# First attention of a Perceiver block: two heads of a pair at once, with score matmuls on half of the rows each

**Profile.** How to read it: one execution, slowest core, us unless ns; L and a number is a source line. 1 busy time by engine, 2 the same in 40 slices (tenths; PEclk the granted TensorE clock), 3 DMA queues, 4 the chain that set the end, 5 groups by cost and what they waited for, 6 DMA issues and landing times.

```text
span 715.2 us, 11109 instructions
## 1 busy us (share of the span) xinstructions
PE 601.6 (84%) x3900; PEld 420.7 (59%) x3900; DVE 491.7 (69%) x984; ACT 377.8 (53%) x652; POOL 217.0 (30%) x204
## 2 busy tenths in 40 slices
PE   7978899999999998988978947668605888879997
PEld 5355566666666665768643312227305667679996
DVE  3435778887777784289765799999498454547765
ACT  2324566666666667364453766663933133546663
POOL 7031440799910000100000004440040010168884
PEclk9999999999999999998997977779957999899998
DMA  8589236447656342462470000000000596000000
GB/s 223 89 119 122 31 39 73 60 61 82 75 62 74 50 128 56 124 213 66 107 215 1 0 0 1 1 0 0 1 0 0 214 431 266 1 1 1 2 1 16
DMA packets 33042, 53.74 MB, mean 75 GB/s; under 512 B 11870, under 2 KB 26946, under 8 KB 30794
## 3 DMA queue, kind: packets, MB, share of 16 engines
q1 hardware_dynamic: 32924, 53.01, 33.8%
q10 hardware_dynamic: 64, 0.03, 0.0%
HBM read 37.01 MB, written 1.10 MB: 53 GB/s over the span
## 4 chain that ended last, share of the span: by engine, by line
PE 55%; DVE 24%; DMA 6%; SPq 5%; issue 4%; ACT 4%; DVEq 1%; POOL 0%; ACTq 0%; POOLq 0%
PE PS L649 9%; PE PS L641 7%; PE PS L666 7%; PE PS L1067 7%; DVE y L1814 5%; DVE EB L1856 4%; DMA qst<-rows 4%; PE PS L1081 3%; PE PS L948 3%; PE PS L937 3%; SPq L376 2%; PE PS L748 2%; PE PS L626 2%; DVE m L1818 1%; PE PS L825 1%
## 5 line engine op out<-in xcount | busy, mean ns | idle before, releaser
L1160 ACT ACTIVATE prob<-PS 128x512 f32<-128x512 f32 x256 | 139.0, 595 | 75.0 <-PE PS L649 74.5
L1585 DVE TENSOR_REDUCE mxp<-PS 128x1 f32<-128x1024 f32 x128 | 150.5, 1218 | 38.6 <-PE PS L641 38.1
L649 PEld LDWEIGHTS PS<-qst,kst 128*128 128x128 f32 x512 | 74.0, 188 | 42.5 <-ACT prob L1160 31.9
L649 PE MATMUL PS<-qst,kst 128*128 128x256 f32 x512 | 92.0, 300 | 6.0 <-ACT prob L1160 3.5
L641 PE MATMUL PS<-kst,qst 128*128 128x512 f32 x256 | 73.3, 406 | 5.8 <-DMA kst<-k_lo 3.0
L1527 POOL TENSOR_TENSOR AM<-AM,EB 128x4096 f32<-128x4096 f32 x4 | 35.4, 8854 | 124.9 <-ACT EB L1294 124.9
L666 PE MATMUL PS<-prob,vst 128*17 128x256 f32 x1024 | 67.7, 382 | 0.9 <-ACT prob L1160 0.9
L1067 PE MATMUL PS<-z_part,gu_part 128*128 128x256 f32 x432 | 59.5, 288 | 1.6 <-POOL gu_part L1537 1.4
L1067 PEld LDWEIGHTS PS<-z_part,gu_part 128*128 128x128 f32 x432 | 55.0, 194 | 2.1 <-POOL gu_part L1537 1.4
L1814 DVE MAX8 y<-Asc 128x8 f32<-128x128 f32 x256 | 50.9, 276 | 5.7 <-ACT Asc L1269 5.7
L641 PEld LDWEIGHTS PS<-kst,qst 128*128 128x128 f32 x256 | 42.3, 188 | 19.7 <-issue 8.2
(11 more groups left out here) (378 smaller groups left out, 1054.1 us busy)
## 6 DMA issues: line engine op xcount, KB each, us to landing
kst<-k_hi SPq DMA_DIRECT2D x32, 256.0 KB, 6.6
gup<-in_gupT_dram SPq DMA_DIRECT2D x4, 2048.0 KB, 23.7
kst<-k_lo SPq DMA_DIRECT2D x16, 256.0 KB, 8.4
down<-in_downT_dram SPq DMA_DIRECT2D x4, 1024.0 KB, 26.2
ctxT<-in_ctxT_dram SPq DMA_DIRECT2D x6, 512.0 KB, 6.8
ctxn<-in_ctx_dram SPq DMA_DIRECT2D x1, 3072.0 KB, 15.3
opart<-ostage SPq DMA_DIRECT2D x128, 16.0 KB, 2.2
ctxT<-in_ctxT_dram SPq DMA_DIRECT2D x1, 2048.0 KB, 8.8
```

The lines of the kernel that those rows point to most:

```text
L649: last = nc.tensor.matmul(bank(4 + j % 2)[:, u * T:(u + 1) * T], kst[:, h // 2 % STACKS, (2 * j + u) * P:(2 * j + u + 1) * P], qst[:, h % ...
L1160: nc.scalar.activation(prob[:, i % BUFS, :], bank(4 + i % 2), ACT.Exp, scale=HD ** -0.5)\
L1585: nc.vector.reduce_max(mxp[:, n, s:s + 1], PS[:, 2 * (s % 2):2 * (s % 2) + 2, :].rearrange("p a b -> p (a b)"), AX).then_inc(S("s_free"), 1)
```

**Timings so far.**

| what | value |
|---|---|
| median of 3 runs | 719.24 us (717.82 to 720.25) |
| the profiled execution's own time | 716.96 us |
| its span | 715.2 us |
| first turned-score matmul of the first head | 75.77 us from the span's start |
| last weighing of the last head | starts at 291.04 us |
| 170 to 210 us: TensorE, VectorE, ScalarE busy | 38.96, 32.24, 25.19 of 40 us |
| 170 to 210 us: granted TensorE clock | 1.00 of 2.4 GHz |
| exponential of a slot (128x512), ScalarE | 595 ns, 256 times |
| maximum of a chunk (128x1024), VectorE | 1218 ns, 128 times |

**Task.**

```python
def _L0_xattn_ref(x, context, context_mask, Wq, Wk, Wv, Wo):
    ...
    q = (x @ Wq).reshape(B, N, HEADS, hd).transpose(0, 2, 1, 3)
    k = (context @ Wk).reshape(B, M, HEADS, hd).transpose(0, 2, 1, 3)
    v = (context @ Wv).reshape(B, M, HEADS, hd).transpose(0, 2, 1, 3)
    scores = jnp.einsum('bhid,bhjd->bhij', q, k) * scale
    scores = jnp.where(context_mask[:, None, None, :], scores, max_neg)
    attn = jax.nn.softmax(scores, axis=-1)
    out = jnp.einsum('bhij,bhjd->bhid', attn, v)
    out = out.transpose(0, 2, 1, 3).reshape(B, N, DIM)
    return out @ Wo
...
x = x + _L0_xattn_ref(_layernorm(x, axis=-1), ctx_768, mask_BxS2_bf1, ...)
```

**Change tried.** Both heads of a pair now advance together: of every four slots two belong to head 0 and two to head 1 (in the last pair the heads still follow one another). Score matmuls read only the 49 or 51 rows that a head uses, of partitions 0 to 63 or 64 to 127. Behind each slot's turned scores of one head, one 512-key half of a maxima chunk of the other head of the next pair is issued. The maxima of both heads make one row step per pair, and its two copies are issued by SyncE's queue behind that pair's loads and gathers. The sums of a pair share one PSUM bank, opened by zero matmuls, and ScalarE, in place of VectorE, copies them out, in slots 4 and 6 of the next pair. The memset of the whole key stack on GpSimd is gone.

```diff
-        S_NEXT = {1: (6, 7)}
-        S_AFTER = {5: (0, 1), 9: (2, 3), 13: (4, 5)}
-        EARLY = 6
-        M_AT = 5
-        M_OUT = 9
+        LEAD = 3
+        QB = 4
+        MROW_AT = 4 * (GS - LEAD) + 3
+        split_at = GS - LEAD
+
+        def sums_of(p, par):
+
+            if p == PAIRS - 1:
+                return bank(6 + (p + par) % 2)[:, 0:T]
+            return bank(6 + p % 2)[:, par * T:(par + 1) * T]
+
+        zeros = rows[0:1, :, :].bitcast(BF16)
+
+        def slot_of(p, i):
+
+            if p == PAIRS - 1:
+                return divmod(i, SLOTS)
+            return i % 4 // 2, 2 * (i // 4) + i % 2
+
...
 
-            def load_queries(h):
-
-                if h >= 4:
-                    sp.wait_ge(S("st_full"), SLOTS * (h - 3))
-                b, f = 64 * (h % 2), slice(HD * (h % 8), HD * (h % 8 + 1))
-                for r, part in enumerate((0, 1, 0)):
-                    frm = (q_hi, q_lo)[part][f, 0, :] if h < 4 else q_scratch[part, f, h // 8, :]
-                    move(qst[b + HD * r:b + HD * (r + 1), h % 4, :], frm, f"q_in{h % 4}")
-                if h < 4:
-                    sp.dma_start(qst[b + 48:b + 49, h % 4, :].bitcast(F32), rows_scratch[2:3, 0:T])\
-                        .then_inc(S(f"q_in{h % 4}"), 16)
+            def load_queries(p):
+
+                for par in range(2):
+                    h, b = 2 * p + par, 64 * par
+                    f = slice(HD * (h % 8), HD * (h % 8 + 1))
+                    for r, part in enumerate((0, 1, 0)):
+                        frm = (q_hi, q_lo)[part][f, 0, :] if h < 4 else q_scratch[part, f, h // 8, :]
+                        move(qst[b + HD * r:b + HD * (r + 1), p % QB, :], frm, f"q_in{p % QB}")
+                    if p < QB:
+                        sp.dma_start(qst[b + 48:b + 49, p % QB, :].bitcast(F32), rows_scratch[2:3, 0:T])\
+                            .then_inc(S(f"q_in{p % QB}"), 16)
+
+            def send_max(p):
+
+                sp.wait_ge(S("mrow_ready"), p + 1)
+                for r in range(2):
+                    move(qst[49 + r:P:64, p % QB, :], mrow[96:98, r, :], "m_in")
 
             def gather_head(h):
 
-                sp.wait_ge(S("o_staged"), h + 3)
+                sp.wait_ge(S("o_staged"), h + 1)
...
@@ -459,7 +478,10 @@
             sp.wait_ge(S("q_out"), 32)
             for par in range(2):
                 load_stack(2, par)
+            load_queries(2)
             sp.wait_ge(S("kv_low"), 2 * CH)
+            send_max(0)
+            load_queries(3)
 
             def load(to, rows_, done):
...
             for p in range(PAIRS):
+                if p >= 1:
+                    sp.wait_ge(S("st_full"), 2 * SLOTS * p)
+                    if p + 2 < PAIRS:
+                        for par in range(2):
+                            load_stack(p + 2, par)
+                    if p + 3 < PAIRS:
+                        load_queries(p + 3)
+                    for par in range(2):
+                        gather_head(2 * (p - 1) + par)
                 if p == PAIRS - 2:
                     for n in range(STACKS):
                         sp.wait_ge(S(f"kst_in{n}"), 96 * ((PAIRS - 1 - n) // STACKS + 1))
-                if 1 <= p <= PAIRS - STACKS:
-                    load_stack(p + STACKS - 1, 1)
-                if p + 2 < PAIRS:
-                    load_queries(2 * p + 4)
-                else:
-                    load_weights(3 * (p - PAIRS + 2))
-                gather_head(2 * p)
-                if p + 2 >= PAIRS:
-                    load_weights(3 * (p - PAIRS + 2) + 1)
+                    for part in range(3):
+                        load_weights(part)
                 if p + 1 < PAIRS:
-                    if p + 2 < PAIRS:
-
-                        if p + STACKS < PAIRS:
-                            sp.wait_ge(S("st_full"), 2 * SLOTS * (p + 1))
-                            load_stack(p + STACKS, 0)
-                        load_queries(2 * p + 5)
-                    else:
-                        load_weights(2)
-                gather_head(2 * p + 1)
+                    send_max(p + 1)
+            for part in (3, 4):
+                load_weights(part)
+            for par in range(2):
+                gather_head(H - 2 + par)
 
             for n, name in enumerate(("L0_ffn_w_gate", "L0_ffn_w_up")):
                 load(wraw[:, n, 0:5, :], A[name][0:5 * P, :].rearrange("(i p) n -> p i n", p=P), "wffn_in")
...
-            def scores(h, s):
-
-                t, c = s // 4, s % 4
+            def scores_half(n, par, u):
+
+                p, s = divmod(n, GS)
+                t, c = divmod(s, 4)
+                b = 64 * par
+                cs = slice(c * 1024 + u * 512, c * 1024 + (u + 1) * 512)
+                if s == 0 and u == 0 and par == 0:
+                    pe.wait_ge(S(f"kst_in{p % STACKS}"), 96 * (p // STACKS + 1))
+                    pe.wait_ge(S(f"q_in{p % QB}"), 128 + 96 * (p // QB))
+                if u == 0:
+                    pe.wait_ge(S("s_free"), 2 * n + par + 1)
+                last = nc.tensor.matmul(bank(2 * par + u), qst[b:b + 49, p % QB, t * P:(t + 1) * P],
+                                        kst[b:b + 49, p % STACKS, cs], start=True, stop=True)
+                if u == 1:
+                    last.then_inc(S("s_full"), 1)
+
+            def scores_pair(n):
+
                 for u in range(2):
-                    last = nc.tensor.matmul(bank(2 * (s % 2) + u), qst[:, h % 4, t * P:(t + 1) * P],
-                                            kst[:, h // 2 % STACKS, c * 1024 + u * 512:c * 1024 + (u + 1) * 512],
-                                            start=True, stop=True)
-                last.then_inc(S("s_full"), 1)
-
-            def scores_t(h, j):
-
+                    for par in range(2):
+                        scores_half(n, par, u)
+
+            def scores_t(p, i):
+
+                par, j = slot_of(p, i)
+                b = 64 * par
                 for u in range(2):
-                    last = nc.tensor.matmul(bank(4 + j % 2)[:, u * T:(u + 1) * T],
-                                            kst[:, h // 2 % STACKS, (2 * j + u) * P:(2 * j + u + 1) * P],
-                                            qst[:, h % 4, :], start=True, stop=True)
+                    last = nc.tensor.matmul(bank(4 + i % 2)[:, u * T:(u + 1) * T],
+                                            kst[b:b + 51, p % STACKS, (2 * j + u) * P:(2 * j + u + 1) * P],
+                                            qst[b:b + 51, p % QB, :], start=True, stop=True)
                 last.then_inc(S("st_full"), 1)
 
-            def max_row(h):
-
+            def max_row(p):
+
+                pe.wait_ge(S("m_ready"), p + 1)
+                if p >= 2:
+                    pe.wait_ge(S("o_staged"), 2 * (p - 1))
                 for t in range(TT):
-                    last = nc.tensor.matmul(bank(6 + h % 2)[96:97, t * P:(t + 1) * P], mx[:, h % 2, t:t + 1], ident[:, :],
+                    last = nc.tensor.matmul(bank(6 + p % 2)[96:98, t * P:(t + 1) * P], mx[:, t, :], ident[:, :],
                                             start=True, stop=True)
                 last.then_inc(S("mrow_full"), 1)
 
-            def weigh(p, par, j):
-
+            def open_sums(p):
+
+                pe.wait_ge(S("mrow_ready"), p + 1)
+                if p >= 2:
+                    pe.wait_ge(S("o_staged"), 2 * (p - 1))
+                for g in range(GROUPS if p < PAIRS - 1 else 0):
+                    nc.tensor.matmul(bank(6 + p % 2)[32 * g:32 * g + HD + 1, :], zeros[:, 1, 0:HD + 1], zeros[:, 0, 0:2 * T],
+                                     start=True, stop=False)
+
+            def weigh(p, i):
+
+                par, j = slot_of(p, i)
                 for u in range(2):
                     kt = 2 * j + u
                     b = 32 * (kt % GROUPS)
-                    last = nc.tensor.matmul(bank(6 + par)[b:b + HD + 1, 0:T], vst[:, kt, p * 2 + par, :],
-                                            prob[:, j % BUFS, u * T:(u + 1) * T],
-                                            start=(kt < GROUPS), stop=(kt >= KT - GROUPS))
+                    last = nc.tensor.matmul(sums_of(p, par)[b:b + HD + 1], vst[:, kt, p * 2 + par, :],
+                                            prob[:, i % BUFS, u * T:(u + 1) * T],
+                                            start=(kt < GROUPS and p == PAIRS - 1),
+                                            stop=(kt >= KT - GROUPS and (par == 1 or p == PAIRS - 1)))
                 last.then_inc(S("pv_done"), 1)
 
             def pair(p):
                 for i in range(2 * SLOTS):
-                    par, j = divmod(i, SLOTS)
-                    h = 2 * p + par
                     n = 2 * SLOTS * p + i + AHEAD
                     if n < SLOTS * H:
                         slot_t(n)
-                    if j == M_AT and h + 1 < H:
-                        pe.wait_ge(S("m_ready"), h + 2)
-                        pe.wait_ge(S("mrow_ready"), h + 1)
```

(227 more changed lines are left out.)

**Estimate beforehand.** SyncE's queue was taken to bound the middle pairs at 29 us each. Queue 5 to 6 us and later start 5 us, less about 1 us for each of three pairs, were summed to some 9 us more: 728 us, range 714 to 738.

**Effect.** Slower: a run takes 4.8% more time than it did.

The changed kernel takes 752.6 us (748.91 to 757.97, 4 runs) against 718.53 us: 1.0477 times as long (95% interval 1.0407 to 1.0547), 34 us slower. The profiled execution took 757.97 us, its span is 756.1 us, 40.9 us more than before. All of that had arisen when the last weighing of the first attention started, at 333.57 us against 291.04 us, 42.5 us later.

What follows compares the result with a forecast made beforehand.

Steps and rivals of the forecast that it cites:

- The batch does not end on the score matmuls, so a pair goes to about 25.5 us: First attention: overlapping score matmuls frees unneeded TensorE time; one maxima row saved takes a pair from 26.4–27.6 to about 25.5 us.
- SyncE's queue needs 29 us per middle pair: Middle pairs: copies, gathers and the row's two copies set a 29 us period, 5 to 6 us more over four or five pairs.
- The first row waits behind eight query and mask copies, so the first slots start near 81 us: Attention start: copies of some 7 us precede the first maxima row; first slots near 81 instead of 75.8 us, 5 us later.
- Together some 9 us: Whole kernel: queue 5 to 6 us, later start 5 us, first, seventh and eighth pairs giving back about 1 us each.
- The way to the other side, a queue that stalls less than twice as long: SyncE's queue: six key copies and queries stall less; pairs about 25.5 us, kernel about 709 us; faster by over 0.3%: 0.22.

**Why the prediction was wrong.**

It gave 728 us, 714 to 738, slower; measured were 752.6 us. The direction was right, and what it counted was nearly right. What it left out was about three times larger: TensorE's clock.

**The main cause** is that TensorE ran 24 of the attention's 64 batches at half clock, 1.2 in place of 2.4 GHz, where the kernel before ran none. A batch, four slots of turned scores and exponential with their weighing, then takes 4.54 us in place of 3.10 us. Score matmuls that read 49 or 51 of the 128 rows are what makes this possible: put into the kernel before, with nothing moved, they alone made it 1.0269 times as long, some 19 us, with 15 weighings at half clock in the profiled execution and no wait for a row longer than before. In the changed kernel's last pair, giving the score matmuls all 128 rows, with the order of work as it was, brought the stretch from first slot to last weighing from 36.7 to 25.5 us.

**The second condition** is the waits that SyncE's queue makes. In the middle pairs with their maxima chunks, half rows mostly held the full clock until TensorE stood still for 3.0 to 4.4 us for the maxima row. With dummy matmuls in those waits the clock was 1.00 from 120 to 270 us, in place of 0.80, and the kernel took 740.9 us. With the query copies of four pairs left out of the queue, and so waits of at most 1.40 us, it was 1.00 there too. A long wait was not needed everywhere: with half rows in the kernel before, a fall came at 196 us after a wait of 0.73 us, and in the changed kernel's last pair one came without any such wait.

**How the 34 us divide.** Filling the waits won 11.7 us: that is the net cost of the slow middle batches. It is less than 13 times 1.44 us (4.54 less 3.10), since a faster pair only waits longer for the queue: with the waits filled, the rows of the middle pairs were still sent 28.8 to 29.6 us apart. The kernel with filled waits still had 11 slow weighings, at the start and in the last pair; at 1.44 us each that is 15.8 us, or 13.7 us at the 11.2 us that nine of them cost in the changed kernel's last pair. Of its 22.4 us over the kernel before (740.9 against 718.5) this leaves 6.6 to 8.7 us for everything else. So the clock cost 25 to 27 us and the rest 7 to 9 us. This division is an estimate; only the 11.7, the 11.2 and the 22.4 us are measured differences.

**Point by point.**

- *The batch does not end on the score matmuls, so a pair goes to about 25.5 us.* Right at full clock: 3.11 us per batch. But this is the step that failed, for it took the full clock for granted in every batch, and no term of the sum had the clock in it. What the runs showed in its place is 24 batches of 4.54 us, worth the 25 to 27 us above.
- *SyncE's queue needs 29 us per middle pair.* Right where the queue did not pause: 28.7, 29.3 and 29.4 us between the key copies of successive pairs. A fourth such cycle took 37.0 us (141.04 to 178.05), since the queue itself waited there for slots at half clock. With the query copies of four pairs left out, the rows came 25.9 to 26.6 us apart.
- *The first row waits behind eight query and mask copies, so the first slots start near 81 us.* Right: 82.27 us.
- *Together some 9 us.* Its terms as written (5 to 6 us, and 5, less 3) add up to 7 to 8 us. Nearly right either way: 7 to 9 us by the division above. With all rows and the shorter queue together, the last weighing still started 12.8 us later than before, 6.1 us of it the later first slot.
- *The way to the other side, a queue that stalls less than twice as long.* It did not come to matter: six key copies and six query copies held the queue for 17.1 us (207.31 to 224.44), 1.9 times the 8.94 us of three and three, and the cycle stayed at 28.7 to 29.4 us.

There were signs in the profile before. The forecast itself had TensorE stand still for about 3.5 us per middle pair (29 us of queue less 25.5 us of slots), in an attention whose clock had been 1.00 and whose TensorE had been busy for 38.96 of 40 us. That the clock could fall at all was to be seen in a later stretch of the kernel before, where TensorE was busy for less than half of the time and the clock was 0.74 (busy time of PE, PEld, DVE, ACT and POOL in 60 us, then clock, DMA share and GB/s):

```profile
500.00:560.00 60.00, 28.32 (x147) 22.05 (x145) 44.12 (x88) 29.62 (x26) 8.84 (x1) 0.74 0.00 1
```

The Trainium skill (TensorE: Matmul & The Clock Gate, Part 1, "What's actually happening") says that a gate lets either half or all of the clock's pulses through, by how busy the engine has lately been. The traces agree on the two levels, in the 1.06 and 1.91 us of the same weighing at a granted clock of 1.00 and 0.50. By the busy time of the profile they do not bear the rest out: half rows in the kernel before had TensorE listed as busy for 42.00 of 42 us at half clock, where all rows had 40.49 of 42 us at the full clock. That matmuls on half of the rows matter is what the runs of this case show.

**Where the overlap went.** It is real: a turned-score matmul and a maxima chunk's half of the other head start within 0.01 us of each other (208.33 us), and in the new order a batch takes 3.11 us with half rows against 3.34 us with all rows. The Trainium skill (TensorE: Matmul & The Clock Gate, Part 3, "Packing small matmuls — row/col tiling") says that matmuls on different row groups run concurrently; the trace agrees. But the old order already had its batches at 3.10 us with all rows, and half rows put into it alone left them at 3.09 us at full clock. So there was nothing for the overlap to shorten: a batch ends on the round of turned scores, exponential and weighing, whether the chunks cost TensorE anything or not.

**What stays open.** What ends a slow stretch was not tried: in the changed kernel the clock came back at 174 and 264 us in the middle of steady batches. The slow weighings at the start were not taken apart either: TensorE stood still right before the first slots for 0.54 us in the changed kernel and for 4.28 us with fewer query copies, and 2 and 7 weighings were slow there; with all rows none was, after 1.96 us. Nor do the runs tell the rows left out from what comes with them, the turns between matmuls on half and on all rows. That rows of zeros would count like rows left out is unlikely: the kernel before multiplied zeros in the query stack on half of its rows and kept the clock.

**What to carry to other kernels.**

Packing two matmuls side by side on half of the rows each can pay only where TensorE's own time ends the batch (in the new order it took 0.23 us off a batch of 3.34 us). Where a round trip through another engine ends it, nothing is won, and in this kernel score matmuls on half of the rows lost the full clock. Before such a change, read which wait ends a batch, and count a term for the clock in every stretch where the engine will do less or stand still: here 1.44 us for each batch of 3.10 us. A small copy that the next stage waits for should not be put behind the bulk copies of the same queue: here it made waits of up to 4.4 us.

**What the runs showed of the hardware that was not expected.**

- TensorE's granted clock fell to half while the engine was listed as busy for 42.00 of 42 us (half rows in the kernel before, 198 to 240 us); with all 128 rows in the same order it did not fall. A busy engine in the profile is not a guarantee of the full clock.
- After the changed kernel's waits of 3.0 and 3.9 us the half clock lasted for about 24 and 32 us, long past the wait, but after the one of 4.4 us only for one weighing. The same middle pairs in the run with all rows in the last pair alone had one slow weighing after 3.9 us, five after 2.5 us and one after 4.5 us, so the length of the wait alone does not decide how long the clock stays down. With all rows everywhere it was one weighing each after 1.73 and 2.40 us.
- The changed kernel's times spread over 9 us (748.91 to 757.97), those of the kernel before over 2.6 us (717.62 to 720.25) beside them and over 5.2 us in seven more executions (716.3 to 721.46). The changed kernel's granted clock over the whole span varied along with its time, 0.859 in the slowest execution and 0.867 to 0.869 in the others. With fewer query copies the four executions went from 727.63 us at 0.903 to 746.44 us at 0.865.
